# Repacking the rotary heads of a gated cross-attention kernel, two heads to a partition column

## The chip, the cores and the metric

The kernel runs on one core of a Trainium2 chip. The metric is the device time of one execution in microseconds (us), from repeated runs; a profiled execution gives the trace. The engines are TensorE (PE in the rows, with its weight loads as PEld), VectorE (DVE), ScalarE (ACT), GpSimd (POOL) and SyncE (SP), which here only issues DMA transfers.

## What is computed

Sixteen batches of 256 query rows of width 256 attend to 77 context rows, with 16 heads of 64 dims and rotary positions on queries and keys; a mixture of 8 experts with 2 per token follows. Cut to what matters:

```python
q = rope((layer_norm(ln(x)) @ Wq + bq).reshape(b, sq, 16, 64).transpose(0, 2, 1, 3))
k = rope((layer_norm(ctx) @ Wk + bk).reshape(b, sk, 16, 64).transpose(0, 2, 1, 3))
v = (layer_norm(ctx) @ Wv + bv).reshape(b, sk, 16, 64).transpose(0, 2, 1, 3)
attn = softmax(where(valid, q @ k.T / 8, -inf))
x = x + tanh(g_xattn) * ((attn @ v) @ Wo + bo)
top2, w = top_k(ln(x) @ gate, 2), softmax(of the two logits)
x = x + tanh(g_ffn) * sum(w * ((silu(xn @ w0) * (xn @ w1)) @ wo))
```

`rope` turns each pair of neighbouring dims (2i, 2i+1) by an angle that depends on the position and on i: every result needs the value itself times a cosine and its pair partner times a sine.

## The kernel before

Each matrix product of two operands is done as three products of 16-bit halves (`mm3`: high by high, high by low, low by high); a "hi" copy on ScalarE and a "lo" subtraction on VectorE or GpSimd make the halves.

Stage one is attention and routing. The work of a batch b is 8 units j = 0 to 7: unit j takes head group g = j // 2 (four heads) and row half t = j % 2. Every engine runs the same list of steps (b, j) in order and meets the others only through semaphores. The steps of batches 3 to 13 are a loop, the others are written out. In a step TensorE does the scores of unit n, the transposes of the weights of unit n-1, their product with v for n-2, the transpose of that output for n-3 and the output projection for n-4. For a unit VectorE takes the row maximum `nmx`, ScalarE the exponentials `e` and the copies `pTh` and `oTh`, and VectorE `pTl`, `rs`, `o` and `oTl`.

Queries, keys and values of the next batch are made in the same steps. Tables say at which step: `Q_AT` (groups 0 to 3 at j = 2, 4, 6 and 0), `K_AT` (halves at 3 and 7), `V_AT` (halves at 5 and 1). For a query group, step Q: TensorE projects it and ScalarE writes `qs` with the bias; Q+1: VectorE multiplies it by the cosines (`qt1`, L848), GpSimd its partner by the sines (`qt2`, shown as qt, L1115); Q+2: VectorE adds them (`qp`, L843); Q+3: ScalarE makes `qh`, GpSimd `ql` (L1127). Keys go likewise: `ks`; `kt1` on VectorE (L825) and `kt2` on GpSimd, then their sum `kp` on GpSimd; `kch` on ScalarE and `kcl` on GpSimd (both shown as kst); then four DMA transfers by SP place them in `kbd`.

A column block of Q holds one of the two dims of each pair: 4 heads by 32 pairs on 128 partitions, the partner in the other block (a = 0, 1) on the same partition. So the partner is read by reversing a dimension, and `kbd` is block diagonal with four heads of 77 columns, 308 wide (`GW`). The scores of a unit are six matmuls of 308 columns (two values of a, three products each).

Steps also hold a LayerNorm for the next input and one for the second half (`rstd`, a power on GpSimd, L1094 and L1097; its shift `nb` on VectorE, L797 and L819), the routing (`Mh` at j = 3, `prod` at j = 4, list records written by GpSimd at j = 7, 0, 1, 2), the split of the expert weights (`w0h`... on ScalarE at `HI_AT`, `w0l`... on GpSimd at `LO_AT`, L1131), and the residual: GpSimd adds the output bias `cx` to `xres` at j = 2 (L1120), VectorE adds the attention output at j = 3.

Stage two runs 71 tiles of 128 (token, expert) pairs in expert order, of which the last ones have no pairs: GpSimd gathers rows, PE does three products, and GpSimd adds the rows to the output in HBM by an indirect DMA with accumulation (L1165). A tile that starts another expert, or has no pairs, waits for the landing of the tile ahead (`turnp`, L1159).

## Time and profile before

| what | value |
|---|---|
| median of 3 runs | 959.97 us (958.65 to 963.37) |
| profiled execution | 958.22 us, its span 956.3 us |
| granted TensorE clock, mean | 0.974 of full speed |
| busy share of the span | PE 90%, PEld 69%, DVE 69%, ACT 62%, POOL 66% |

The span goes from the first to the last instruction of the profiled execution. In a timeline row the columns are start in us, length in us, engine, line, operation, tile written and tiles read, shapes, count, and in brackets the idle time ahead of it with what ended it. Lengths on one engine may overlap a little; the distance from start to start is what an instruction takes of its engine.

### The profile page before, as it was taken

To read this page: it belongs to the slowest core of one execution; us is meant where nothing else is said; L and a number is where in the kernel's file an instruction comes from. 1 tells how busy PE (TensorE), PEld (TensorE's weight loads), DVE (VectorE), ACT (ScalarE), POOL (GpSimd) and SP (SyncE) were. 2 spreads that over 40 slices of the span, in tenths; PEclk is the share of its full clock that TensorE was granted. 3 is DMA by queue.
4 is the path that set the end of the run, shared out by engine and by line. 5 is a ranking of instruction groups with operands and counts; after the bars stand their busy time and mean duration, and the time that the engine had idled before them with its cause. 6 is when DMAs were issued, how large, how long until landed. Compare 5 with 4: busy or idle time off the path is not lost. (4 is left out here: it accounts for less than half of the span.)

```text
span 956.3 us, 27002 instructions
## 1 busy us (share of the span) xinstructions
PE 864.4 (90%) x8022; PEld 659.4 (69%) x8023; DVE 661.6 (69%) x1751; ACT 592.9 (62%) x1655; POOL 634.0 (66%) x622
## 2 busy tenths in 40 slices
PE   6899998999999999999999998349999999999991
PEld 6678877778778778878878776326665666666660
DVE  4678899898998898899899999624443434434430
ACT  4478877878877877878878876224444444444440
POOL 2646667677768768767867765525667666667652
...
GB/s 233 67 22 84 64 72 57 63 51 74 62 67 59 63 90 33 67 88 32 76 79 32 70 74 26 39 53 121 127 123 128 120 127 122 121 131 127 121 118 34
DMA packets 169467, 79.28 MB, mean 83 GB/s; under 512 B 129674, under 2 KB 162146, under 8 KB 169410
## 3 DMA queue, kind: packets, MB, share of 16 engines
...
q14 instruction: 27, 0.22, 0.1%
...
## 5 line engine op out<-in xcount | busy, mean ns | idle before, releaser
L629 ACT ACTIVATE e<-bank,nmx 128x77 f32<-128x77 f32 x512 | 123.6, 326 | 87.0 <-DVE nmx L785 86.4
L1165 POOL DMA_INDIRECT out_dram<-wql,pair x71 | 112.7, 1587 | 68.8 <-issue 52.4
L1127 POOL TENSOR_TENSOR ql<-qp,qh 128x512 bf16<-128x512 f32 x64 | 78.9, 1233 | 70.8 <-ACT qh L666 69.9
L1115 POOL TENSOR_TENSOR qt<-qs,cst 128x512 f32<-128x512 f32 x64 | 83.1, 1298 | 52.9 <-ACT qs L704 41.2
L791 DVE TENSOR_TENSOR pTl<-bank,pTh 77x512 bf16<-77x512 f32 x128 | 86.9, 679 | 24.8 <-ACT pTh L621 24.5
L1153 POOL DMA_INDIRECT wkh<-xn_rows,pair x71 | 72.8, 1025 | 36.1 <-issue 19.8
L621 ACT ACTIVATE pTh<-bank 77x512 f16<-77x512 f32 x128 | 76.1, 594 | 18.3 <-PE bank L443 16.4
L443 PE MATMUL bank<-cst,e 128*77 128x128 f32 x512 | 77.8, 275 | 2.0 <-ACT e L629 2.0
L390 PE MATMUL bank<-kbd,qh 128*128 128x308 f16 x256 | 76.0, 297 | 2.2 <-DMA kbd<-kst 2.2
L390 PE MATMUL bank<-woh,oTh 128*128 128x256 f16 x256 | 69.7, 272 | 8.2 <-DVE xres L833 7.9
L1145 POOL DMA_INDIRECT pair_list<-rec,adr x64 | 65.7, 1026 | 16.0 <-issue 11.3
L391 PE MATMUL bank<-kbd,qh 128*128 128x308 bf16 x256 | 75.4, 295 | 0.0
L392 PE MATMUL bank<-kbd,ql 128*128 128x308 f16 x256 | 75.4, 295 | 0.0
L392 PE MATMUL bank<-xTh,wql 128*128 128x256 f16 x256 | 71.5, 279 | 0.0
L391 PE MATMUL bank<-xTl,wqh 128*128 128x256 bf16 x256 | 71.5, 279 | 0.0
L390 PE MATMUL bank<-xTh,wqh 128*128 128x256 f16 x256 | 71.5, 279 | 0.0
L392 PE MATMUL bank<-woh,oTl 128*128 128x256 f16 x256 | 69.8, 273 | 0.0
L391 PE MATMUL bank<-wol,oTh 128*128 128x256 bf16 x256 | 69.7, 272 | 0.0
L443 PEld LDWEIGHTS bank<-cst,e 128*77 128x77 f32 x512 | 62.2, 147 | 9.8 <-ACT e L629 5.6
L730 ACT ACTIVATE wql<-bank,pair 128x256 f32<-128x256 f32 x71 | 33.6, 473 | 54.4 <-PE bank L392 54.4
L390 PE MATMUL bank<-vh,pTh 77*128 77x65 f16 x512 | 60.2, 195 | 7.6 <-DVE o L807 7.6
L785 DVE TENSOR_REDUCE nmx<-bank 128x4 f32<-128x308 f32 x128 | 59.4, 464 | 8.0 <-PE bank L392 5.9
...
## 6 DMA issues: line engine op xcount, KB each, us to landing
stage<-in_L_ffn_w_kernel_dram SPq DMA_DIRECT2D x32, 256.0 KB
kbd<-kst SPq DMA_DIRECT2D x128, 38.5 KB
xin<-in_x_dram SPq DMA_DIRECT2D x16, 256.0 KB
stage<-in_L_ffn_wo_kernel_dram SPq DMA_DIRECT2D x16, 256.0 KB
xres<-in_x_dram SPq DMA_DIRECT2D x16, 256.0 KB
out_dram<-xres SPq DMA_DIRECT2D x16, 256.0 KB, 2.2
xn_rows<-xn SPq DMA_DIRECT2D x16, 256.0 KB, 2.2
...
```

Of the source, the lines that this page charges most:

```text
L390: nc.tensor.matmul(out_ap, lh, rh, start=first, stop=False, skip_group_check=not check)
L391: nc.tensor.matmul(out_ap, lh, rl, start=False, stop=False, skip_group_check=not check)
L392: return nc.tensor.matmul(out_ap, ll, rh, start=False, stop=last, skip_group_check=not check)
L443: last = nc.tensor.transpose(bT[0:SK, h * P:(h + 1) * P], e[:, jj % 2, h * SK:(h + 1) * SK], ident)
L621: nc.scalar.activation(pTh[:, jj % 2, :, :].rearrange("p h q -> p (h q)"), bT[0:SK, :], ACT.Copy).then_inc(s["pT_hi"], 1)
L629: last = nc.scalar.activation(e[:, j % 2, cols], bS[j % 2][:, cols], ACT.Exp, bias=nmx[:, j % 2, h:h + 1])
L791: V.tensor_tensor(pTl[:, jj % 2, :, :].rearrange("p h q -> p (h q)"), bT[0:SK, :], pTh[:, jj % 2, :, :].rearrange("p h q -> p (h q)"), ALU ...
L1115: Q.tensor_tensor(qt2[:, :, :], qs[:, ::-1, :], sines, ALU.mult).then_inc(s["qt2_done"], 1)
L1127: Q.tensor_tensor(ql[:, g, :, :], qp[:, :, :], qh[:, g, :, :], ALU.subtract).then_inc(s["q_ready"], 1)
L1145: nc.gpsimd.indirect_dma_start(list_dram.ap(), bass.IndirectOffsetOnAxis(adr[:, i:i + 1], 0), rec[:, i, :], None).then_inc(s["list_out"], 16)
L1153: Q.indirect_dma_start(xg[:, kk % 4, :], None, xn_dram.ap(), bass.IndirectOffsetOnAxis(pair[:, kk, 0:1], 0)).then_inc(s[f"gathered{kk % 4} ...
L1165: Q.indirect_dma_start(out, bass.IndirectOffsetOnAxis(pair[:, kk, 0:1], 0), yw[:, kk % 4, :], None, compute_op=ALU.add).then_inc(s[f"scatt ...
```

## The change

- A column block now holds both dims of each pair for two heads (2 dims by 2 heads by 32 pairs on 128 partitions). A partner then lies 64 partitions away. SP fetches it by two DMA transfers of 64 partitions each, per query group and key half, into `qsw` and `ksw` (two buffers each); GpSimd multiplies these by the sines. That product moves from step Q+1 to Q+2 for queries, and for keys to `K_TURN`.
- The scores are two pairs by three products of 154 columns (`PW`) instead of six of 308.
- The second key half is made at step 5 instead of 7 and the first value half at 7 instead of 5; key splits and placing stand at steps 5 and 1. The expert splits move (`HI_AT`, `LO_AT`), the records move by one step.
- The key bias comes from one matmul per half (`krow` by `kpick`), so that `ks` is one copy of 308 columns instead of four with a bias. The output bias comes from one matmul of 512 columns per batch (`sel` by `cxr`), so that the two additions on GpSimd go. Both rows are made at the start; sixteen small DMA transfers put the biases in the new order.
- The last batch has its own record buffers. Tiles of stage two run in reversed order, so the empty ones come first. A few buffers share memory.

```diff
--- before.py
+++ after.py
...
+        krow, kpick = sb("krow", [64, P], f16), sb("kpick", [64, 2 * G, SK], f16)
+        bqp, bkp = sb("bqp", [P, 2 * G], f32), sb("bkp", [P, 2 * G], f32)
         bqc, bkc, bvc = sb("bqc", [P, 2 * G], f32), sb("bkc", [P, 2 * G], f32), sb("bvc", [P, 2 * G], f32)
-        cx = sb("cx", [P, D], f32)
...
-        kbd, kst = sb("kbd", [P, 2, 2, 2, 2, GW], f16), sb("kst", [P, 2, 2, 2, SK], f16)
+        kbd, kst = sb("kbd", [P, 2, 2, 2, 2, PW], f16), sb("kst", [P, 2, 2, 2, SK], f16)
+        qsw, ksw = sb("qsw", [P, 2, 2, S], f32), sb("ksw", [P, 2, 2, 2, SK], f32)
...
-        K_AT = ((3, 1), (7, 1))
-        V_AT = ((5, 1), (1, 0))
+        K_AT = ((3, 1), (5, 1))
+        K_TURN, K_SPLIT, K_PLACE = ((5, 1), (7, 1)), ((5, 1), (1, 0)), ((5, 1), (1, 0))
+        V_AT = ((7, 1), (1, 0))
         X_AT, C_AT = (1, 1), (2, 1)
-        HI_AT, LO_AT, RECORDS_AT = (2, 4, 5), (3, 6, 6), {7: (0,), 0: (1,), 1: (2,), 2: (3,)}
+        HI_AT, LO_AT, RECORDS_AT = (2, 3, 4), (3, 4, 6), {7: (), 0: (0,), 1: (1,), 2: (2,), 3: (3,)}
...
-        P1 = {"G": -2, "V1": 0, "Tc": 1, "K0": 1, "R": -2, "V0": 1, "K1": 1}
+        P1 = {"G": -2, "V1": 0, "Tc": 1, "K0": 1, "R": -2, "K1": 1, "V0": 1}
...
+        def swap_halves(sp, to, frm, name):
+
+            for at in (0, P // 2):
+                sp.dma_start(to[at:at + P // 2, :], frm[P // 2 - at:P - at, :]).then_inc(s[name], 16)
...
+            for g, rel in due(b, j, Q_AT, 1):
+                c = b + rel
+                wait(sp, "p0_free", turn(P0, f"Q{g}", b, rel) + 1)
+                swap_halves(sp, qsw[:, g % 2, :, :].rearrange("p r s -> p (r s)"), qs[:, :, :].rearrange("p r s -> p (r s)"), "q_swapped")
+            for half, rel in due(b, j, K_AT, 1):
+                c = b + rel
+                wait(sp, "p1_free", turn(P1, f"K{half}", b, rel) + 1)
+                swap_halves(sp, ksw[:, half, :, :, :].rearrange("p g r k -> p (g r k)"), ks[:, :, :, :].rearrange("p g r k -> p (g r k)"), "k_swapped")
+            for half, rel in due(b, j, K_PLACE):
 
                 c = b + rel
                 wait(sp, "k_lo", c * 2 + half + 1)
-                for h in range(HG):
-                    rows = slice(h * 32, h * 32 + 32)
-                    sp.dma_start(kbd[rows, half, :, :, :, h * SK:(h + 1) * SK].rearrange("p w g a k -> p (w g a) k"),
+                for at in range(0, P, 32):
+                    rows, u = slice(at, at + 32), at // 32 % 2
+                    sp.dma_start(kbd[rows, half, :, :, :, u * SK:(u + 1) * SK].rearrange("p w g a k -> p (w g a) k"),
...
+            for n, to, frm in ((2, bqp, bqc), (3, bkp, bkc)):
+                sp.wait_ge(s["bias_ready"], n)
+                for a in range(2):
+                    for h in range(HG):
+                        at = a * 64 + (h % 2) * 32
+                        sp.dma_start(to[at:at + 32, h // 2::2], frm[h * 32:h * 32 + 32, a::2],
+                                     allow_slow_non_contiguous=True).then_inc(s["bias_put"], 16)
...
+            nc.tensor.matmul(bP1[:, 0:GW], krow[:, :], kpick[:, half * 4:half * 4 + 4, :].rearrange("p c k -> p (c k)"),
+                             start=True, stop=False, skip_group_check=True)
             for i in range(4):
                 g, a = 2 * half + i // 2, i % 2
                 for k in range(KC):
                     last = mm3(pe, bP1[:, i * SK:(i + 1) * SK], wkh[:, k, g, a, :], wkl[:, k, g, a, :],
-                               cTh[:, k, :], cTl[:, k, :], k == 0, k == KC - 1)
+                               cTh[:, k, :], cTl[:, k, :], False, k == KC - 1, check=False)
...
-                for a in range(2):
-                    last = mm3(pe, dst, qh[:, g, a, cols], ql[:, g, a, cols], kh[:, g // 2, g % 2, a, :], kl[:, g // 2, g % 2, a, :],
-                               False, a == 1, check=False)
+                for pr in range(2):
+                    last = mm3(pe, dst[:, pr * PW:(pr + 1) * PW], qh[:, g, pr, cols], ql[:, g, pr, cols],
+                               kh[:, g // 2, g % 2, pr, :], kl[:, g // 2, g % 2, pr, :], False, True, check=False)
...
+                    nc.tensor.matmul(bY[:, :], sel[:, :], cxr[:, :].unsqueeze(1).broadcast_to([P, T, D]), start=True, stop=False,
+                                     skip_group_check=True)
...
-            for half, rel in due(b, j, K_AT, 2):
+            for half, rel in due(b, j, K_SPLIT):
...
-                wait(act, "kt2_done", c * 2 + half)
-                for i in range(4):
-                    g, a = 2 * half + i // 2, i % 2
-                    last = nc.scalar.activation(ks[:, i // 2, a, :], bP1[:, i * SK:(i + 1) * SK], ACT.Identity,
-                                                bias=bkc[:, 2 * g + a:2 * g + a + 1])
-                last.then_inc(s["p1_free"], 1)
+                wait(act, "k_swapped", (c * 2 + half) * 2 * 16)
+                nc.scalar.activation(ks[:, :, :, :].rearrange("p g a k -> p (g a k)"), bP1[:, 0:GW], ACT.Copy).then_inc(s["p1_free"], 1)
             for g, rel in due(b, j, Q_AT):
                 c = b + rel
                 wait(act, "p0_full", turn(P0, f"Q{g}", b, rel) + 1)
                 wait(act, "qt1_done", c * G + g)
-                wait(act, "qt2_done", c * G + g)
+                wait(act, "q_swapped", (c * G + g) * 2 * 16)
                 for a in range(2):
                     last = nc.scalar.activation(qs[:, a, :], bP0[:, a * S:(a + 1) * S], ACT.Identity,
-                                                bias=bqc[:, 2 * g + a:2 * g + a + 1])
+                                                bias=bqp[:, 2 * g + a:2 * g + a + 1])
...
-                wait(dve, "xc_done", b * T)
+                wait(dve, "xres_in", b * 16)
...
-            wait(dve, "list_out", c * 16 * T * TOPK)
+            if not which:
+                wait(dve, "list_out", c * 16 * T * TOPK)
...
+            V.memset(kcol, 0.0).then_inc(s["krow_col"], 1)
+            dve.wait_ge(s["bias_put"], 256)
+            V.tensor_copy(khead, bkp[:, :]).then_inc(s["krow_col"], 1)
+            dve.wait_ge(s["krow_col"], 2)
+            V.tensor_copy(kcol[:, 0:8], khead).then_inc(s["krow_col"], 1)
+            V.tensor_tensor(krest, bkp[:, :], khead, ALU.subtract).then_inc(s["krow_col"], 1)
+            dve.wait_ge(s["krow_col"], 4)
+            V.tensor_scalar(kcol[:, 32:40], krest, 2048.0, None, ALU.mult).then_inc(s["krow_col"], 1)
+            V.tensor_copy(kpick[0:32, :, :], cst[0:32, C_ID:C_ID + 8].unsqueeze(2).broadcast_to([32, 8, SK])).then_inc(s["krow_ready"], 1)
+            V.tensor_scalar(kpick[32:64, :, :], cst[32:64, C_ID + 32:C_ID + 40].unsqueeze(2).broadcast_to([32, 8, SK]), 2.0 ** -11, None,
+                            ALU.mult).then_inc(s["krow_ready"], 1)
+            dve.wait_ge(s["krow_ps"], 1)
+            V.tensor_copy(krow[:, :], bT[0:64, 0:P]).then_inc(s["krow_ready"], 1)
...
-            link(V.tensor_scalar(tabe[:, :], etf[:, :], float(NE - 1), float(KC), ALU.min, ALU.mult))
-            link(V.tensor_tensor(tabc[:, :], clf[:, :], jcol, ALU.add))
+            link(V.tensor_scalar(tabe[:, :], etf[:, ::-1], float(NE - 1), float(KC), ALU.min, ALU.mult))
+            link(V.tensor_tensor(tabc[:, :], clf[:, ::-1], cst[:, C_J:C_J + TILES][:, ::-1], ALU.add))
             new, old = slice(1, TILES), slice(0, TILES - 1)
-            link(V.tensor_tensor(firstf[:, new], etf[0:1, new], etf[0:1, old], ALU.subtract))
-            link(V.tensor_tensor(firstf[:, new], firstf[:, new], cmpb[0:1, old, NE - 1], ALU.add))
+            etr, padr = etf[0:1, :][:, ::-1], cmpb[0:1, :, NE - 1][:, ::-1]
+            link(V.tensor_tensor(firstf[:, new], etr[:, old], etr[:, new], ALU.subtract))
+            link(V.tensor_tensor(firstf[:, new], firstf[:, new], padr[:, new], ALU.add))
...
-            for half, rel in due(b, j, K_AT, 1):
-                c = b + rel
-                wait(pool, "p1_free", turn(P1, f"K{half}", b, rel) + 1)
+            for g, rel in due(b, j, Q_AT, 2):
+                c = b + rel
+                wait(pool, "q_swapped", (c * G + g + 1) * 2 * 16)
+                wait(pool, "qp_done", c * G + g)
+                Q.tensor_tensor(qt2[:, :, :], qsw[:, g % 2, :, :], sines.unsqueeze(1).broadcast_to([P, 2, S]), ALU.mult).then_inc(s["qt2_done"], 1)
+            for half, rel in due(b, j, K_TURN):
+                c = b + rel
+                wait(pool, "k_swapped", (c * 2 + half + 1) * 2 * 16)
                 wait(pool, "kp_done", c * 2 + half)
-                Q.tensor_tensor(kt2[:, :, :, :], ks[:, :, ::-1, :], sines[:, :, 0:SK].unsqueeze(1).broadcast_to([P, 2, 2, SK]),
-                                ALU.mult).then_inc(s["kt2_done"], 1)
-            for half, rel in due(b, j, K_AT, 1):
+                Q.tensor_tensor(kt2[:, :, :, :].rearrange("p g a k -> p (g a) k"), ksw[:, half, :, :, :].rearrange("p g a k -> p (g a) k"),
...
-            for g, rel in due(b, j, Q_AT, 1):
-                c = b + rel
-                wait(pool, "p0_free", turn(P0, f"Q{g}", b, rel) + 1)
-                wait(pool, "qp_done", c * G + g)
-                Q.tensor_tensor(qt2[:, :, :], qs[:, ::-1, :], sines, ALU.mult).then_inc(s["qt2_done"], 1)
-            if j == 2 and has(b - 1):
-
-                wait(pool, "xres_in", b * 16)
-                for t in range(T):
-                    Q.tensor_tensor(xres[:, t, :], xres[:, t, :], cx[:, :], ALU.add).then_inc(s["xc_done"], 1)
...
+            for half, rel in due(b, j, K_SPLIT):
...
```

## Rows read from the trace of the kernel before

**Rows 1.** Busy time by engine, the periodic stretch of stage one (columns named in the first line).

```profile
core 0: us, PE busy (x) PEld busy (x) DVE busy (x) ACT busy (x) POOL busy (x), PEclk, DMA share, GB/s
...
122.89:582.96 460.07, 435.23 (x4931) 365.83 (x4928) 421.78 (x1206) 361.02 (x1099) 341.19 (x324) 1.00 0.23 63
```

**Rows 2.** Groups of instructions, 122.89 to 582.96 us: VectorE's row maximum.

```profile
L785 DVE TENSOR_REDUCE nmx<-bank 128x4 f32<-128x308 f32 x104 | 48.2, 463 | 2.2 <-issue 2.2
```

**Rows 3.** Timeline of VectorE, 300 to 337 us.

```profile
301.11 0.45 DVE L785 TENSOR_REDUCE nmx<-bank 128x4 f32<-128x308 f32 x1
...
303.64 1.07 DVE L918 TENSOR_TENSOR Mh<-oh 128x16 f16<-128x16 f32 x1
...
305.29 1.05 DVE L848 TENSOR_TENSOR qt<-qs,cst 128x512 f32<-128x512 f32 x1
...
308.38 0.47 DVE L825 TENSOR_TENSOR kt<-ks,cst 128x308 f32<-128x308 f32 x1
...
309.75 0.68 DVE L843 TENSOR_TENSOR qp<-qt 128x512 f32<-128x512 f32 x1
...
314.31 0.68 DVE L868 TENSOR_TENSOR vl<-bank,vh 77x512 bf16<-77x512 f32 x1
...
315.90 1.03 DVE L797 SCALAR_TENSOR_TENSOR nb<-mv,rstd 128x2 f32<-128x2 f32 x1
...
322.10 0.74 DVE L887 BATCH_NORM_STATS2 st<-xin 128x6 f32<-128x256 f32 x2
...
328.98 0.69 DVE L791 TENSOR_TENSOR pTl<-bank,pTh 77x512 bf16<-77x512 f32 x1 [1.24 <-ACT pTh L621]
```

**Rows 4.** Timeline of GpSimd, 300 to 337 us.

```profile
303.52 1.15 POOL L1127 TENSOR_TENSOR ql<-qp,qh 128x512 bf16<-128x512 f32 x1 [0.18 <-ACT qh L666]
...
315.05 0.72 POOL L1097 TENSOR_TENSOR rstd<-vv,mhalf 128x2 f32<-128x2 f32 x1
315.76 1.15 POOL L1131 TENSOR_TENSOR w1l<-stage,w1h 128x512 f32 x1
...
333.05 0.99 POOL L1145 DMA_INDIRECT pair_list<-rec,adr  x1 [0.15 <-issue]
334.06 1.87 POOL L1120 TENSOR_TENSOR xres<-xres,cx 128x256 f32<-128x256 f32 x2
```

**Rows 5.** Timeline of ScalarE, 300 to 337 us.

```profile
313.00 0.60 ACT L679 ACTIVATE vh<-bank 77x512 f16<-77x512 f32 x1
...
321.99 1.01 ACT L695 ACTIVATE ks<-bank,bkc 128x77 f32<-128x77 f32 x4
...
326.17 0.84 ACT L704 ACTIVATE qs<-bank,bqc 128x256 f32<-128x256 f32 x2 [0.53 <-PE bank L392]
...
331.41 0.48 ACT L687 ACTIVATE kst<-kp 128x308 f16<-128x308 f32 x1
```

**Rows 6.** Timeline of TensorE, 300 to 337 us.

```profile
311.66 0.29 PE L390 MATMUL bank<-kbd,qh 128*128 128x308 f16 x1
...
312.06 0.30 PE L390 MATMUL bank<-kbd,qh 128*128 128x308 f16 x1
```

**Rows 7.** DMA issues: line, engine, KB each, median us from issue to landing.

```profile
out_dram<-xres SPq DMA_DIRECT2D x16, 256.0 KB, 2.2
```

**Rows 8.** Timelines of the start, 0 to 75 us: VectorE, ScalarE, SyncE, TensorE.

```profile
23.87 0.16 DVE L998 TENSOR_TENSOR bkc<-bkc,bank 128x8 f32<-128x8 f32 x1 [3.62 <-PE bank L574]
...
29.34 0.97 ACT L695 ACTIVATE ks<-bank,bkc 128x77 f32<-128x77 f32 x4 [1.71 <-PE bank L392]
...
36.74 2.73 SPq L255 DMA_DIRECT2D kbd<-kst  x4
...
41.19 0.41 PE L390 MATMUL bank<-kbd,qh 128*128 128x308 f16 x1 [1.33 <-DMA kbd<-kst]
```

**Rows 9.** Timelines of the end, 925 to 957 us: ScalarE, GpSimd.

```profile
938.01 0.47 ACT L730 ACTIVATE wql<-bank,pair 128x256 f32<-128x256 f32 x1 [1.46 <-PE bank L392]
...
946.90 0.18 POOL L1159 TENSOR_TENSOR turnp<-mhalf 1x1 f32<-1x1 f32 x1 [2.23 <-DMA out_dram<-wql,pair]
947.84 1.56 POOL L1165 DMA_INDIRECT out_dram<-wql,pair  x1 [0.75 <-issue]
```

More of the change, by code:

```diff
@@ L23 @@
 GW = HG * SK
+PW = 2 * SK
 VW = DH + 1
@@ L583, in _ @@
             pe.wait_ge(s["w_lo"], 4 * KC)
-            run_first(pe, tensor_step, (-1, 2), (-1, 4))
+            run_first(pe, tensor_step, (-1, 2), (-1, 2))
+            pe.wait_ge(s["krow_col"], 5)
+            nc.tensor.transpose(bT[0:64, 0:P], kcol, ident).then_inc(s["krow_ps"], 1)
+            pe.wait_ge(s["krow_ready"], 3)
+            run_first(pe, tensor_step, (-1, 3), (-1, 4))
             pe.wait_ge(s["w_lo"], 5 * KC)
@@ L648, in scalar_step @@
                 nc.scalar.activation(x2T[:, :, :, :].rearrange("p t k q -> p (t k q)"), bP0[:, :], ACT.Copy).then_inc(s["p0_free"], 1)
-            if j in HI_AT and has(b):
-                i = HI_AT.index(j)
-                wait(act, "w_in", b * 48 + 48)
-                nc.scalar.activation(expert(i, b, 0), stage[:, i, :], ACT.Copy).then_inc(s["wsplit_hi"], 1)
+            for i, at in enumerate(HI_AT):
+                if j == at and has(b):
+                    wait(act, "w_in", b * 48 + 48)
+                    nc.scalar.activation(expert(i, b, 0), stage[:, i, :], ACT.Copy).then_inc(s["wsplit_hi"], 1)
             if j == 3 and has(b - 2):
@@ L680, in scalar_step @@
                                      ACT.Copy).then_inc(s["v_hi"], 1)
-            for half, rel in due(b, j, K_AT, 2):
+            for half, rel in due(b, j, K_SPLIT):
                 c = b + rel
                 wait(act, "kp_done", c * 2 + half + 1)
-                wait(act, "k_placed", (c * 2 + half) * HG * 16)
+                wait(act, "k_placed", (c * 2 + half) * 4 * 16)
                 wait(act, "scores_done", (c - 1) * U + 4 * half + 4)
@@ L744, in _ @@
                 act.wait_ge(s[name], 16)
-                r = raw.rearrange("p (k g q a) -> p k g a q", k=KC, g=G, a=2)
+                r = raw.rearrange("p (k c u i a) -> p k a c u i", k=KC, u=2, i=32, a=2)
+                h = hi[:, :, :, :, :].rearrange("p k g r (a u i) -> p k a (g r) u i", a=2, i=32)
                 for k in range(KC):
-                    nc.scalar.activation(hi[:, k], r[:, k], ACT.Copy, scale=g[:, k:k + 1]).then_inc(s["w_hi"], 1)
+                    for a in range(2):
+                        last = nc.scalar.activation(h[:, k, a], r[:, k, a], ACT.Copy, scale=g[:, k:k + 1])
+                    last.then_inc(s["w_hi"], 1)
             act.wait_ge(s["wv_in"], 16)
@@ L935, in route_places @@
             V, c = nc.vector, b - 2
+            which = int(isinstance(c, int) and c == B - 1)
+            rec, adr = rec2[:, which], adr2[:, which]
             wait(dve, "route2", c * NR2 + 4)
             V.tensor_reduce(rk[:, :, :].rearrange("p t s -> p (t s)"), prod[:, :, :, :].rearrange("p t s n -> p (t s) n"), AX.X, ALU.add).then_inc(s["route2"], 1)
-            wait(dve, "list_out", c * 16 * T * TOPK)
+            if not which:
+                wait(dve, "list_out", c * 16 * T * TOPK)
             wts = rec[:, :, 1].bitcast(f32).rearrange("p (t s) -> p t s", s=TOPK)
@@ L977, in _ @@
                 dve.wait_ge(s[name], 16)
-                r = raw.rearrange("p (k g q a) -> p k g a q", k=KC, g=G, a=2)
+                r = raw.rearrange("p (k c u i a) -> p k a c u i", k=KC, u=2, i=32, a=2)
+                h, l = (w[:, :, :, :, :].rearrange("p k g r (a u i) -> p k a (g r) u i", a=2, i=32) for w in (hi, lo))
                 for k in range(KC):
@@ L1084, in records_due @@
                 return tuple(range(T * TOPK)) if isinstance(b, int) and b >= B else RECORDS_AT[7]
-            if j in (0, 1, 2) and has(b - 3) and not (isinstance(b, int) and b - 1 >= B):
+            if j in (0, 1, 2, 3) and has(b - 3) and not (isinstance(b, int) and b - 1 >= B):
                 return RECORDS_AT[j]
@@ L1131, in gpsimd_step @@
                     Q.tensor_tensor(expert(i, b, 1), stage[:, i, :], expert(i, b, 0), ALU.subtract).then_inc(s["wsplit"], 1)
-            for half, rel in due(b, j, K_AT, 2):
+            for half, rel in due(b, j, K_SPLIT):
                 c = b + rel
@@ L1136, in gpsimd_step, with store_records @@
                 Q.tensor_tensor(kcl[:, :, :, :], kp[:, :, :, :], kch[:, :, :, :], ALU.subtract).then_inc(s["k_lo"], 1)
+            if j == 7 and has(b - 2) and not due(b, j, Q_AT, 3):
+                wait(pool, "route2", (b - 1) * NR2)
             if rows := records_due(b, j):
-                if j == 7 and not due(b, j, Q_AT, 3):
-                    wait(pool, "route2", (b - 1) * NR2)
-                store_records(rows)
-        def store_records(which):
+                store_records(rows, b - 2 if j == 7 else b - 3)
+        def store_records(which, c):
+            last = int(isinstance(c, int) and c == B - 1)
+            rec, adr = rec2[:, last], adr2[:, last]
             for i in which:
```

63 lines of the change are left out of this document (42 added, 21 removed).

## The prediction

> **What bounds the kernel now.** I read the busy time by stretch first, then the groups of VectorE, then one batch on each engine in the timelines, and last the start and the end. From 122.89 to 582.96 us stage one repeats itself batch by batch. There TensorE is busy 435 of 460 us, VectorE 422, ScalarE 361, GpSimd 341 [rows 1]. So two engines are nearly full, and a saving on one alone need not show. The row maximum of VectorE stands 104 times in this stretch [rows 2]; a batch has 8, so it is 13 batches of 35.4 us each. On VectorE I looked for idle time: in one batch the only large gap is the 1.24 us ahead of `pTl` at 328.98, which waits for ScalarE [rows 3]. What else is lost hides inside instructions. `Mh` has 16 elements and lasts 1.07 us; it ends at 304.71, with GpSimd's `ql`, which ends at 304.67 [rows 3, 4]. `nb` has two elements, starts at 315.90 after `rstd` has ended, lasts 1.03 us and ends at 316.93, while the expert split `w1l`, which GpSimd began at once behind `rstd`, ends at 316.91 [rows 3, 4]. `qt` at 305.29 needs 1.05 us where `qp` at 309.75 needs 0.68 [rows 3]. An operation of VectorE with all its inputs in SBUF waits here for GpSimd's running one to end.
>
> The Trainium skill (SBUF — State Buffer, "Who interferes with whom") says it as a rule: a VectorE instruction with two SBUF inputs and a GpSimd instruction that reads SBUF exclude each other, and the first to start keeps the port for its whole length. By that rule `qp` would lose a whole `w1l` wherever GpSimd begins one between `qt2` and `qp`; without it the sum below would be some 13 us lower. The `nb` row agrees with the rule.
>
> So in stage one VectorE and its order against GpSimd set the pace, with TensorE close behind; stage two is outside the change except at its ends.
>
> **What the change removes for TensorE.** Two score matmuls of 308 columns three apart start at 311.66 and 312.06 [rows 6], 0.133 us each. Half the columns save at most half, 0.067, times 48 a batch: 3.2 us (at least nothing, if a fixed part ruled). It adds two key-bias matmuls of 308 columns and one of 512, about 0.13, 0.13 and 0.22 by their columns. Net 2.7 us a batch less for TensorE. I take none of it as gain by itself, since VectorE does the same instructions as before; what TensorE's speed can end is the 0.53 us that ScalarE waits at 326.17 [rows 5].
>
> **Stage one, step by step, a batch.** Times are the start-to-start distances of these rows; j is the step.
>
> Steps 3 and 4: +0.7. `w1h` (0.5 of ScalarE) now precedes `qh`, so `ql` starts 2.9 instead of 2.4 (303.52 less 301.11) after the row maximum of step 3. `Mh` then runs ahead of it: -0.9. `qt1` of group 0 meets `ql` instead: it would start at 3.3 and gets the port at 4.1: +0.4 more than it loses now. On GpSimd follow, in order, `w0l` (1.15, delayed by `qt1` to end at 5.7), a record (1.0 and 0.15 of waiting, to 6.8) and only then `qt2` of group 0 (1.27, `kt1` ahead of it, to 8.4). Until now this product was made a step earlier, with a step to spare; now `qp` stands right behind it. By its order in VectorE's queue `qp` would start at about 8.1 (309.75 less 301.11, and 0.5 less by what `Mh` and `qt1` gain); it waits for `qt2` and then, as `nb` does now, for the `w1l` that GpSimd starts at once (1.15 [rows 4], to 9.5). So the row maximum of step 5 comes 9.95 after that of step 3 instead of 9.24. Bounds: -0.9 if nothing holds `qp`, +1.5 if the port is lost twice.
>
> Steps 5 and 6: +0.4. `vl` (0.6, at 314.31) leaves step 5. But `nb` of step 6 is tied to GpSimd: `ql`, `kcl`, `rstd`, and what GpSimd starts behind it; that chain hardly moves, and behind `rstd` now stands `qt2` (1.27) where `w1l` (1.15) stood. So the 0.6 goes into waiting for `rstd`. `kt1` of the second half (0.39, row at 308.38) moves here: +0.4. Bounds -0.6 and +0.9.
>
> Step 7: +1.1. `vl` comes in ahead of the statistics that start at 322.10 (+0.6), and waits for `vh`: ScalarE makes `vh` where `ks` stood, from 321.99, and it lasts 0.60 [rows 5], so `vl` starts near 322.6 (+0.5). Bounds +0.6 and +1.3.
>
> Steps 0 and 1: -0.8. ScalarE paces them: exponentials, `qs`, input normalization, `pTh`. Its 0.53 wait goes, and `nb` of step 0 is no longer behind a key product (0.26). `kt1` leaves step 0, which only lengthens the wait for `pTh`. Bounds -1.5 and 0.
>
> Step 2: +0.7. `kch` on ScalarE (331.41), `kcl`, the record (333.05, to 334.04) keep their place. Then GpSimd added the bias (334.06, 1.87), now it makes `qt2` of group 3, to 335.3. VectorE's `qp`, which started at 334.4, waits for that: its follower starts at 336.0 instead of 335.3. Bounds -0.3 and +1.0.
>
> Together 0.7 + 0.4 + 1.1 - 0.8 + 0.7 = 2.1 a batch, times 13: **+27 us**.
>
> The exchange itself I cost at nothing. A transfer of 256 KB lands 2.2 us after its issue [rows 7]; one exchange moves 128 KB twice, is issued in the step after its projection and is read a step later, 3 us or more. The cover is SP's queue: the second key half is exchanged behind the four placings of the first (2.7 us for four [rows 8]), so it lands about 0.5 us into step 7, ahead of its use. Were it 2 us later, `ql` of step 7 and `qt2` of step 0 would slip with it and cost up to 1 us a batch. The four key copies that become one save ScalarE 0.5 twice, off the path. The two bias additions leave GpSimd (1.87); that is already in step 2. The records move onto steps 0 to 3, which is in steps 2 and 4.
>
> **The start: +5.** The key bias is ready at 24.0 on VectorE [rows 8]. Then come eight small transfers, between 0.4 and 0.7 each to issue by the 2.73 for four in the same rows, and a landing of 2.2 or so: 30.3. Seven small VectorE operations, a transpose and the copy of `krow`: 2 us more. The first key products could start at 27.5 (`ks` at 29.34), now near 32.5. The exchange adds 3; half a microsecond in `ks` and about 3 of slack between `kp` and SP's placing at 36.74 pay for it. So the first scores, which waited for the placing until 41.19, start at about 46. Bounds +2 and +8. The extra work of the first projection (ScalarE waits for all sixteen transfers) stands within this.
>
> **The end: -8.6.** The last four scatters each wait for the landing of the one ahead (`turnp` at 946.90), and the last starts at 947.84, though its rows were ready at 938.01 + 0.47 [rows 9]. With the empty tiles first the last tile has pairs of the same expert as the one ahead and no such wait: it starts 0.75 after its rows, at 939.2. The first five tiles wait in turn by a fixed rule already, so the empty ones cost nothing there. Bounds -9 and -4. The separate record buffers save nothing measurable; in the trace that wait is over when it is reached.
>
> **Sum.** 956.3 + 27 + 5 - 8.6 = 979.7 for the span. The execution takes 1.9 more than its span and the median of the runs is 1.75 above it: 981.6 and 983.4. I forecast **983 us**, slower.
>
> **Rivals.**
> - *GpSimd in time, faster* (0.2). If `qt2` ends before VectorE reaches `qp` in steps 2 and 4 and no split gets between, steps 3 and 4 give -0.9, step 2 -0.3, the others -0.8, 0 and +0.6: -1.4 a batch, -18, and with start and end 938. For it: GpSimd has 119 of 460 us free and loses 1.87 a batch of work. Against it: `ql` stands ahead of `qt2` and waits for a copy that ScalarE makes late. It decides where `qt2` of group 0 ends within 8.1 us of the row maximum of step 3. If TensorE were the bound, 2.7 a batch would give 921; the 0.5 us of wait at 326.17 is all that the trace has for that.
> - *Gain and waits cancel* (0.1): nothing in stage one, 956.
> - *Starved port or late exchange* (0.1): one microsecond a batch more, 996 and above.
> - The forecast: 0.6, by itself 965 to 995.
>
> The measurement can tell 0.5%, 955.2 to 964.8. Faster 0.2, same 0.1, slower 0.7. The range for 8 in 10 is 945 to 998; it leaves out the better part of the fast rival and the tail of the slow one.
>
> **What would show it.** VectorE's row maxima near 37.2 us a batch apart; `qp` of steps 2 and 4 with idle time ahead, ended by GpSimd's `qt2`, and longer than 0.68 in step 4; `vl` waiting for `vh` in step 7; score matmuls 0.07 apart with TensorE idle some 6 us a batch; the first scores near 46; the last scatter one microsecond behind its rows. I am wrong if `qt2` is ready when `qp` is reached: then the rows show VectorE without those gaps and a batch under 35.

## The result, and the profile of the kernel after

The changed kernel takes 1015.4 us (median of 4 runs, 1013.6 to 1018.0) against 959.4 (4 runs, 958.7 to 963.4): ratio 1.057, 95% interval 1.054 to 1.061. It is slower, as forecast, but by 56 us where 23 were forecast, and outside the range. The profiled execution has a span of 1014.2 us, 57.9 more than before. One of the four executions in experiment 5 was slow as a whole, 1230.4 us at a granted TensorE clock of 0.65, and is left out of the number there.

I split the 57.9 at four marks that both timelines show: VectorE's first and last row maximum, the last rows of the expert stage on ScalarE, and the end.

| stretch | before | after | difference | forecast |
|---|---|---|---|---|
| start to the first row maximum | 42.9 | 51.3 | +8.4 | +5 |
| first to last row maximum | 553.6 | 608.8 | +55.3 | +27 |
| last row maximum to the last rows | 341.5 | 344.6 | +3.1 | 0 |
| last rows to the end | 18.3 | 9.5 | -8.8 | -8.6 |

So nearly all of it lies in stage one. There a settled batch lasts 39.29 us instead of 35.08; both are sums of eight distances between row maxima of VectorE:

| step | 0 | 1 | 2 | 3 | 4 | 5 | 6 | 7 |
|---|---|---|---|---|---|---|---|---|
| before | 3.54 | 5.04 | 3.88 | 5.16 | 4.09 | 4.55 | 4.49 | 4.33 |
| after | 2.95 | 4.96 | 4.61 | 4.58 | **7.23** | 4.48 | 5.01 | 5.47 |

Busy time of the engines in ten batches of the kernel after, and in step 5 of two of its batches; it answers to [rows 1]:

```profile
core 0: us, PE busy (x) PEld busy (x) DVE busy (x) ACT busy (x) POOL busy (x), PEclk, DMA share, GB/s
...
170.78:564.60 393.82, 334.44 (x3823) 277.41 (x3821) 349.15 (x941) 262.70 (x791) 251.38 (x231) 0.97 0.37 92
...
305.12:309.60 4.48, 3.49 (x42) 3.09 (x41) 4.20 (x13) 2.89 (x9) 2.14 (x2) 1.00 0.00 0
...
344.41:348.89 4.48, 4.48 (x48) 3.98 (x46) 4.21 (x13) 2.89 (x9) 2.14 (x2) 0.72 0.00 0
```

TensorE is now busy 33.4 of 39.4 us a batch and its granted clock falls at times. That does not lengthen this step: it lasts 4.48 us at full clock (2.4 GHz) and at 0.72 on average, where the first 2.1 us ran at 0.50 (1.2 GHz). VectorE counts 34.9 us of busy time a batch, 2.5 more than before, with nearly the same instructions. The extra time is inside them. VectorE and GpSimd around step 4 of one batch, and further rows of VectorE that answer to [rows 3, 4]:

```profile
291.84 0.69 DVE L881 TENSOR_TENSOR qp<-qt 128x512 f32<-128x512 f32 x1 [0.93 <-POOL qt L1164]
...
296.63 1.34 DVE L886 TENSOR_TENSOR qt<-qs,cst 128x512 f32<-128x512 f32 x1
297.89 0.47 DVE L823 TENSOR_REDUCE nmx<-bank 128x4 f32<-128x308 f32 x1
...
300.01 2.92 DVE L863 TENSOR_TENSOR kt<-ks,cst 128x308 f32<-128x308 f32 x1
...
302.95 0.65 DVE L965 TENSOR_SCALAR den<-ed 128x2 f32<-128x2 f32 x1
...
303.79 0.81 DVE L969 TENSOR_TENSOR prod<-oh,pos 128x32 f32<-128x32 f32 x1
304.52 0.68 DVE L881 TENSOR_TENSOR qp<-qt 128x512 f32<-128x512 f32 x1
305.12 0.47 DVE L823 TENSOR_REDUCE nmx<-bank 128x4 f32<-128x308 f32 x1
...
308.90 0.79 DVE L898 TENSOR_SCALAR vv<-mv 128x2 f32<-128x2 f32 x1
...
310.62 1.13 DVE L835 SCALAR_TENSOR_TENSOR nb<-mv,rstd 128x2 f32<-128x2 f32 x1
...
317.85 0.69 DVE L906 TENSOR_TENSOR vl<-bank,vh 77x512 bf16<-77x512 f32 x1 [0.34 <-ACT vh L718]
```

```profile
297.39 1.60 POOL L1188 TENSOR_TENSOR w0l<-stage,w0h 128x512 f32 x1
299.14 0.99 POOL L1204 DMA_INDIRECT pair_list<-rec,adr  x1 [0.15 <-issue]
300.16 1.28 POOL L1164 TENSOR_TENSOR qt<-qsw,cst 128x512 f32<-128x512 f32 x1
301.39 1.16 POOL L1188 TENSOR_TENSOR w1l<-stage,w1h 128x512 f32 x1
302.50 1.07 POOL L1169 TENSOR_TENSOR kt<-ksw,cst 128x308 f32<-128x308 f32 x1
303.70 0.84 POOL L1177 TENSOR_TENSOR kp<-kt 128x308 f32<-128x308 f32 x1
...
308.89 0.77 POOL L1193 TENSOR_TENSOR kst<-kp,kst 128x308 bf16<-128x308 f32 x1
```

The key product `kt1` took 0.47 before [rows 3]. Now it starts at 300.01 and ends at 302.93, 0.38 after `w1l`: it stood through all of `qt2` and all of `w1l`, and came in ahead of `kt2` (shown as kt on GpSimd; 1.07 where it takes 0.78 elsewhere). Then `den` (two elements; 0.16 before) and `prod` (0.63 before) lose again, to `kt2` and `kp`. `qp` starts at 304.52 with no wait, `qt2` long done.

The start and the end, for [rows 8] and [rows 9]; the engine stands in each line:

```profile
25.79 5.11 SPq L397 DMA_DIRECT2D bkp<-bkc  x8
...
32.15 0.17 DVE L1069 CAST xn<-bkp 128x8 f16<-128x8 f32 x1 [4.91 <-DMA bkp<-bkc]
...
34.48 0.41 PE L434 MATMUL bank<-kpick,krow 64*128 64x308 f16 x1 [1.20 <-DVE cTl L910]
...
36.60 0.43 ACT L732 ACTIVATE ks<-bank 128x308 f32<-128x308 f32 x1 [3.43 <-PE bank L422]
...
48.86 0.33 PE L420 MATMUL bank<-kbd,qh 128*128 128x154 f16 x1
...
49.10 2.27 DVE L1084 TENSOR_TENSOR wol<-w1l,woh 128x2048 bf16<-128x2048 f32 x1
...
1004.74 0.47 ACT L765 ACTIVATE wql<-bank,pair 128x256 f32<-128x256 f32 x1 [2.58 <-PE bank L422]
...
1005.49 1.56 POOL L1224 DMA_INDIRECT out_dram<-wql,pair  x1 [0.93 <-ACT wql L765]
```

The last scatter starts 0.75 after its rows, as forecast. The first scores come at 48.86 instead of 46.

### The profile page after: what moved, and what is told of

It is laid out like the page before. It is cut to its first block, busy times and chain, and to the rows that moved or that the text cites. A ratio compares the mean times of both kernels' runs of the same rounds, so it can differ in the third digit from the quotient of the medians.

```text
span 1014.2 us, 27236 instructions
## 1 busy us (share of the span) xinstructions
PE 864.1 (85%) x8071; PEld 654.0 (64%) x8072; DVE 694.8 (69%) x1762; ACT 569.7 (56%) x1563; POOL 613.6 (61%) x594
## 4 chain that ended last, share of the span: by engine, by line
PE 32%; issue 24%; DVE 16%; POOL 10%; ACT 8%; DMA 2%; DVEq 1%; ACTq 1%; SPq 0%; POOLq 0%
PE bank L420 4%; PE bank L421 4%; PE bank L422 4%; ACT e L669 4%; PE bank L582 3%; POOL qt L1164 3%; PE bank L583 3%; PE bank L584 3%; PE bank L587 3%; PE bank L585 3%; PE bank L586 3%; DVE nmx L823 3%; POOL pair_list L1204 3%; POOL ql L1184 2%; ACT oTh L676 2%
## 5 line engine op out<-in xcount | busy, mean ns | idle before, releaser
L1184 POOL TENSOR_TENSOR ql<-qp,qh 128x512 bf16<-128x512 f32 x64 | 84.5, 1321 | 151.2 <-ACT qh L705 151.2
L475 PE MATMUL bank<-cst,e 128*77 128x128 f32 x512 | 83.9, 288 | 19.0 <-ACT e L669 18.0
L1212 POOL DMA_INDIRECT wkh<-xn_rows,pair x71 | 76.5, 1077 | 37.1 <-issue 18.9
L1164 POOL TENSOR_TENSOR qt<-qsw,cst 128x512 f32<-128x512 f32 x64 | 81.7, 1276 | 26.8 <-DMA qsw<-qs 26.1
L1204 POOL DMA_INDIRECT pair_list<-rec,adr x64 | 71.0, 1109 | 17.1 <-issue 11.3
L475 PEld LDWEIGHTS bank<-cst,e 128*77 128x77 f32 x512 | 58.2, 154 | 29.3 <-ACT e L669 29.0
L851 DVE TENSOR_TENSOR oTl<-bank,oTh 128x256 bf16<-128x256 f32 x128 | 54.0, 422 | 14.7 <-ACT oTh L676 13.8
L1000 DVE TENSOR_TENSOR qt<-qs,bank 128x512 f32<-128x512 f32 x36 | 24.8, 688 | 57.1 <-ACT qs L759 57.1
L420 PE MATMUL bank<-kbd,qh 128*128 128x154 f16 x256 | 57.4, 238 | 6.8 <-DMA kbd<-kst 6.8
```

What stands on the lines that cost most here:

```text
L420: nc.tensor.matmul(out_ap, lh, rh, start=first, stop=False, skip_group_check=not check)
L475: last = nc.tensor.transpose(bT[0:SK, h * P:(h + 1) * P], e[:, jj % 2, h * SK:(h + 1) * SK], ident)
L1164: Q.tensor_tensor(qt2[:, :, :], qsw[:, g % 2, :, :], sines.unsqueeze(1).broadcast_to([P, 2, S]), ALU.mult).then_inc(s["qt2_done"], 1)
L1184: Q.tensor_tensor(ql[:, g, :, :], qp[:, :, :], qh[:, g, :, :], ALU.subtract).then_inc(s["q_ready"], 1)
L1204: nc.gpsimd.indirect_dma_start(list_dram.ap(), bass.IndirectOffsetOnAxis(adr[:, i:i + 1], 0), rec[:, i, :], None).then_inc(s["list_out"], 16)
```

## The experiments

Each time is the median beside that of the kernel before on the same chip (960 to 961 us in all of them).

**1. Is it the port in step 4?** Theory: the 3.1 us that step 4 gained are `kt1`, and what stands behind it, waiting for the SBUF port. Rival: GpSimd's chain in front of `qp`.

```
 for g, rel in due(b, j, Q_AT, 2):        # GpSimd, qt2
+    if j == 4:
+        wait(pool, "kt1_done", c * 2 + 1)
```

> The changed kernel with one wait added: the query product on GpSimd in step 4 (qt2 of group 0) starts only when VectorE's key product kt1 of that step has ended. Theory, the port: in the changed kernel kt1 of step 4 is ready beside qt2, loses to it and to the split w1l that follows without a gap (2.92 us for a product of 0.47); this is the 1.85 us a batch that the forecast lacked in steps 3 and 4. With kt1 ahead it takes about 0.5, qt2 and w1l end 0.4 later, and the sum qp follows behind them: step 4 shrinks from 7.23 to between 5.6 and 6.6, a batch from 39.3 to 37.7 to 38.7, the execution to 993 to 1007 us. Rival, GpSimd's chain: step 4 lasts as long as it does because qp needs qt2 and what stands behind it, and the length of kt1 is only waiting that would be spent anyway; then qt2 0.4 later costs, and the time stays at 1015 or goes to 1021.

Measured 994.8 us (993.0 to 997.2), ratio 1.035 (1.032 to 1.038); step 4 5.53, a batch 37.58, every other step unchanged to 0.01. A wait added takes 20.6 us away. VectorE, then GpSimd, in step 4 of this run:

```profile
295.23 0.47 DVE L863 TENSOR_TENSOR kt<-ks,cst 128x308 f32<-128x308 f32 x1
...
296.05 1.05 DVE L969 TENSOR_TENSOR prod<-oh,pos 128x32 f32<-128x32 f32 x1
297.14 1.57 DVE L881 TENSOR_TENSOR qp<-qt 128x512 f32<-128x512 f32 x1
...
295.79 1.26 POOL L1166 TENSOR_TENSOR qt<-qsw,cst 128x512 f32<-128x512 f32 x1 [0.44 <-DVE kt L863]
297.02 1.15 POOL L1190 TENSOR_TENSOR w1l<-stage,w1h 128x512 f32 x1
```

`kt1` takes 0.47 again. `qp` now ends behind `w1l`, which is what the prediction had described for this step, and steps 3 and 4 together last 10.11 where it had put 9.95. The rival is out.

**2 and 3. The split elsewhere.**

```
-HI_AT, LO_AT = (2, 3, 4), (3, 4, 6)
+w1l in step 5 behind kp, waiting for qp            (first run)
+HI_AT, LO_AT = (2, 4, 5), (3, 6, 6)                (second run)
```

> The changed kernel with the expert split w1l taken from step 4 and put into step 5 on GpSimd, behind kp and behind a wait for VectorE's sum qp, so that it runs while VectorE reads PSUM. By the port theory kt1 then loses to qt2 alone, or to qt2 and the key product kt2 that now follows it: 1.4 to 2.2 us instead of 2.92, and qp meets no split: step 4 from 7.23 to between 5.7 and 6.5, a batch 38.0 to 38.6, the execution 996 to 1005. By the rival (GpSimd's chain) the split is work that GpSimd has to do in either place, and the time stays within 5 us of 1015.

> The changed kernel with the expert copies and splits in the steps of the kernel before (copies in steps 2, 4, 5; splits in 3, 6, 6). By the port theory step 4 gains as in the run before, to between 5.7 and 6.5, but in step 6 two splits stand behind rstd and qt2, where nb and the sum of step 6 run: up to 1.15 is lost there again. Between 37.9 and 39.3 a batch, 993 to 1015 us, with step 4 shorter and step 6 longer. By the rival that GpSimd's load as a whole sets the pace, no step is shorter without the same loss elsewhere and the time stays at 1015.

Measured 1001.9 (ratio 1.041, 1.038 to 1.044) and 1003.1 (1.044, 1.041 to 1.046), both within what the port theory gave. In the first, step 4 is 6.14: `kt1` loses `qt2` alone, and comes in ahead of `kt2`:

```profile
296.85 1.83 DVE L863 TENSOR_TENSOR kt<-ks,cst 128x308 f32<-128x308 f32 x1
...
297.00 1.28 POOL L1164 TENSOR_TENSOR qt<-qsw,cst 128x512 f32<-128x512 f32 x1
298.23 1.08 POOL L1169 TENSOR_TENSOR kt<-ksw,cst 128x308 f32<-128x308 f32 x1
```

In the second, step 4 falls to 4.83, below what I had expected, and step 5 to 3.95, while step 3 rises to 5.17 and step 6 to 6.55, 1.54 more where I had expected at most 1.15: what was won in one place is partly lost where the splits now stand.

**4. The port kept free for `kt1` and `qp` in step 4.**

```
 qt2 of step 4: +wait kt1_done;  kt2 of the first half: +wait qp_done;  w1l in step 5 behind kp
```

> The changed kernel with the port kept free for VectorE through step 4: GpSimd's qt2 of group 0 waits for kt1, its key product kt2 of the first half waits for the sum qp, and the split w1l stands behind kp in step 5. With kt1 first alone the run before still shows prod (1.05 instead of 0.16) held by qt2, and qp (1.57 instead of 0.68) held by w1l. By the port theory qp now waits for nothing behind qt2: step 4 from 5.53 in that run to about 4.6, a batch from 37.6 to 36.7, the execution 980 to 985 us. Rival: GpSimd then comes late with kp and ql of step 5 (it has kt2, kp and w1l to do between qp and the copy qh), and what step 4 gains steps 5 and 6 lose: 992 to 998.

Measured 1002.4 (ratio 1.043, 1.039 to 1.047): the rival, and more than its 992 to 998. Step 4 is 4.64, as the port theory said, though `prod` still loses to `qt2` (1.05). But step 5 rises to 5.35, and step 7 from 5.47 to between 5.68 and 7.05, another length in each batch. GpSimd's work, moved back, meets `qt1` of step 5 (1.55 us beside `w1l`, where the changed kernel has 0.68).

**5 to 7. Why `kt1` loses twice.** Three small changes: work ahead of `kt1`; the routing's ranks ahead of it; more waits ahead of `w1l`.

```
+for at in range(0, 8, 2): V.memset(spare[:, at:at + 2], 0.0)   # VectorE, ahead of kt1 in step 4
```
```
+route_ranks(dve, b) ahead of kt1 in step 4, in place of behind it
```
```
+for more in ("qp_done", "q_ready", "q_hi"): wait(pool, more, b * G + 1)   # GpSimd, ahead of w1l
```

> The changed kernel with work added: four clearings of two columns each (about 0.06 us each by the shortest rows of the profile) on VectorE ahead of kt1 in step 4, nothing taken away. In the changed kernel kt1 and qt2 begin within 0.15 us of each other (300.01 and 300.16), and kt1 is passed by qt2 and by w1l as well. If that is a matter of the moment (a near tie), kt1 that comes 0.25 later is held by qt2 alone, as in the run with the split taken away (1.83 there): step 4 gets shorter by 0.7 to 1.1 although it does more, 1000 to 1006 us. If GpSimd's chain of instructions without a gap always passes a waiting VectorE, kt1 goes on losing to both, and the time is 1015 to 1020.

> The changed kernel with two groups of VectorE instructions exchanged in step 4, nothing added or removed: the five small operations of the routing ranks (pos to prod) stand ahead of kt1. In the run with the clearings kt1 began at 299.96, ahead of qt2 at 300.06 as before, so that run didn't move it. Now prod is the first operation that meets qt2 (by some 0.25 us after its start, as in the run with kt1 first, where it came through at qt2's end), and kt1 meets w1l. By the port theory VectorE loses qt2 and w1l still, but den and prod no longer lose kt2 and kp on top: step 4 from 7.23 to 5.7 to 6.2, 998 to 1005 us. By GpSimd's chain as the cause no order of VectorE's own work helps, and the time stays at 1015.

> The changed kernel with three waits ahead of w1l in step 4 that are satisfied long before, so that GpSimd takes a little longer from qt2 to w1l and does nothing else differently. The key product kt2, which has one wait more than w1l, lets a held VectorE operation in ahead of it, w1l doesn't. If the pause between two GpSimd operations decides, kt1 now comes in behind qt2: 1.4 to 1.9 us instead of 2.92, step 4 6.1 to 6.6, 998 to 1006 us. If it doesn't decide, step 4 stays at 7.23 and the time at 1015.

The first gave 1014.7 (three runs, 1013.5 to 1021.1; ratio 1.059, 1.052 to 1.066) with step 4 at 7.23; the clearings take no time that shows, and `kt1` begins at 299.96 against `qt2` at 300.06, so the run didn't shift the meeting and decides nothing. The exchange gave 1005.9 (1.048, 1.046 to 1.050), just above the port theory's 998 to 1005: step 4 is 6.36 where 5.7 to 6.2 was expected, and now `den` is the one that stands through both:

```profile
295.97 2.54 DVE L965 TENSOR_SCALAR den<-ed 128x2 f32<-128x2 f32 x1
```

The waits gave 1015.8 (two runs), step 4 7.23, `kt1` 2.93. But `w1l` starts 1.23 after `qt2` with them as without, so they made no longer pause, and this run doesn't test one. What lets a held operation in ahead of `kt2` and not ahead of `w1l` stays open.

**8. The tiles reversed, alone, in the kernel before.**

```
-link(V.tensor_scalar(tabe[:, :], etf[:, :], ...))
+link(V.tensor_scalar(tabe[:, :], etf[:, ::-1], ...))    # and tabc, firstf alike
```

> The kernel before with one part of the change alone: the tiles of the expert stage in reversed order, the empty ones first. By the forecast of the end the last scatter no longer waits for the landing of the one ahead and starts 0.75 us behind its rows instead of 9.4: 8.6 us less, 950.8. The changed kernel shows 9.46 us from the last rows to the end instead of 18.29, which gives 8.8. Rival: the order of the tiles also costs within the stage (from its first to its last rows the changed kernel needs 290.8 us, the one before 288.9), then 2 us of it are lost again: 952.6.

Measured 951.5 (950.6 to 952.0), ratio 0.989 (0.987 to 0.992): 9.6 us less. It is the one run faster than both kernels, and the part of the change worth keeping. ScalarE's last rows and GpSimd's last scatter:

```profile
940.11 0.47 ACT L730 ACTIVATE wql<-bank,pair 128x256 f32<-128x256 f32 x1 [3.51 <-PE bank L392]
...
940.86 1.56 POOL L1166 DMA_INDIRECT out_dram<-wql,pair  x1 [0.88 <-ACT wql L730]
```

**9. The bias transfers on two queues.**

```
-for n, to, frm in ((2, bqp, bqc), (3, bkp, bkc)): ...   # SyncE
+put_bias(sp, 3, bkp, bkc);  put_bias(act, 2, bqp, bqc)  # SyncE and ScalarE
```

> The changed kernel with the eight small transfers of the query bias issued by ScalarE instead of SyncE, so that the eight of the key bias no longer stand behind them (SP issues them at 25.79 though the bias is ready at 23.9, and VectorE waits for their landing at 32.15). By the sum of the start the key bias lands 1.9 us earlier, and with it krow, the key products, the placing and the first scores: first row maximum at 49.4 instead of 51.3, the execution 1.9 us less. Rival: the first scores wait for the query or for the weights instead, and nothing moves.

Measured 1015.0 (two runs). The first row maximum comes at 50.06 instead of 51.30, the key bias at 31.12 instead of 32.15: 1.2 of the 1.9, since the eight transfers themselves take 5.5 us. In the other runs of the changed kernel the first row maximum comes at 51.05 to 51.73. In the median 1.2 can't be told from no change.

**10. The exchange by one transfer.**

```
-for at in (0, P // 2): sp.dma_start(to[at:at + P // 2, :], frm[P // 2 - at:P - at, :])
+sp.dma_start(to[:, :], frm[:, :])
```

> The changed kernel with each exchange of rotary partners made by one transfer of all 128 rows in place of two of 64 rows; the halves are not exchanged, so each row gets itself as its partner. SyncE issues 96 transfers fewer (0.55 us each), and each partner tile lands some 0.5 us sooner. By the forecast the exchange costs nothing, and the time stays within 4 us of 1015. Rival, a late exchange: where GpSimd waits for the second key half (2.35 us in step 7) or for a query, the time would come out 0.5 us a batch or more lower, 1000 to 1008.

Measured 1016.5 (ratio 1.060, 1.057 to 1.063), each settled step as in the changed kernel to 0.01, though GpSimd waits 1.79 instead of 2.35 for the second key half. The exchange is hidden; a late exchange is out.

**11 to 13. The same cause in the kernel before.** With the tiles reversed, GpSimd's splits or `ql` yield to VectorE.

```
 w1l, w2l of step 6:  +wait route2                    (run 11)
 as run 11;  ql of step 3:  +wait qt1_done            (run 12)
 w1l of step 6: +wait ln2_shift;  w2l: +wait qp_done  (run 13)
```

> The kernel before with its tiles reversed (951.5 us) and one wait more: the expert splits w1l and w2l of step 6 on GpSimd start only when VectorE has made the routing's places in that step. By the port theory nb (1.03, of which it needs some 0.2) and qp (0.84 instead of 0.68) of step 6 are no longer held: step 6 from 4.49 to 3.5, a batch from 35.1 to 34.1, 936 to 940 us. Rival: TensorE is busy 33.5 of 35.1 us a batch and takes over as the bound, or the splits come late for GpSimd's next product; then 945 to 952.

> As the run with the splits behind the routing, and besides ql of step 3 waits until VectorE has made Mh and qt1 of that step (1.07 and 1.05 in the profile before, of which they need 0.17 and 0.68). By the port theory alone step 3 goes from 5.16 to 4.0 and a batch to 33.0. But TensorE has 33.5 us of work a batch: by the rows it should stop the gain at 33.5 to 34.0, 928 to 936 us. Rival: ql made 1.5 us later keeps w0l, kt2 and kp waiting and the loss moves to step 4: the time of the run beside it, or 3 to 5 us above.

> The kernel before with its tiles reversed (951.5 us), and in step 6 the split w1l waits for nb alone, the split w2l for the sum qp of that step. Splits that wait for the whole routing began 2.76 us late and made GpSimd late with rstd of the next step: steps 0 and 1 lost 1.0 and 1.8 where step 6 had won 0.9. Here w1l begins 0.3 us later than in the kernel before and w2l 1.1 later, and qt2 behind them had 1.08 of waiting in the kernel before. If that slack covers it, nb costs 0.2 instead of 1.03, step 6 falls from 4.49 to about 3.9 and steps 0 and 1 stay: 942 to 946 us. If any lateness of GpSimd comes back in steps 0 and 1, 951 to 958.

Measured 966.6, 963.0 and 972.1 against 951.5: all slower. The held instructions are freed as expected (`nb` 0.16 instead of 1.03; step 6 3.62 in run 11, step 3 3.89 in run 12), but not step 6 of run 13: it rises to 4.87, for `qp` and an instruction of the routing now meet the two splits (1.01 and 1.08). And step 1 rises from 5.04 to 6.81 in all three: VectorE reaches `qt1` there at another moment of GpSimd's chain. In run 13 it takes 2.97 instead of 0.68, through the rest of `qt2`, all of `ql` and all of the key split:

```profile
301.12 2.97 DVE L848 TENSOR_TENSOR qt<-qs,cst 128x512 f32<-128x512 f32 x1
```

Step 0 in runs 11 and 12, and step 4 in run 12, lose 1.0 besides. My expectation had looked only at waits.

**14 and 15. TensorE's saving, alone.** The kernel before with half the columns in its score matmuls; then with a wait that keeps `qt1` of step 1 ahead of `qt2`.

```
-mm3(pe, dst, qh[:, g, a, cols], ..., kh[:, g // 2, g % 2, a, :], ...)
+mm3(pe, dst[:, half], qh[:, g, a, cols], ..., kh[:, g // 2, g % 2, a, half], ...)
```
```
+if j == 1: wait(pool, "qt1_done", c * G + g + 1)   # GpSimd, ahead of qt2
```

> The kernel before with half of the columns in each score matmul and nothing else changed: each of the two groups of 128 rows writes only its own half of the 308 columns, so half of each score's sum is left out. This is the saving of the change for TensorE alone, 3.2 us a batch by the rows. If TensorE bounds the kernel before, it gives up to 45 us (915 to 930). By the forecast it ends at most the 0.53 that ScalarE waits in step 0, and the latency of the scores where VectorE waits for them: 951 to 960.

> The kernel before with half of the columns in each score matmul (half of each score's sum left out, as in the run before), and besides GpSimd's query product qt2 of step 1 waits for VectorE's qt1. In the run with half columns alone VectorE reached qt1 of step 1 some 0.5 us sooner against GpSimd, lost qt2's rest and the whole ql (2.18 us instead of 0.68), and the batch became longer (35.9 instead of 35.1). If that is the whole of it, qt1 takes 0.68 again, step 1 falls from 6.10 to 4.6 and the batch to 34.4 to 34.6: 943 to 952 us against 963, and the saving of TensorE is worth 0.5 to 0.7 us a batch. Rival: something else lengthens step 1 (TensorE's clock, or GpSimd as a whole), then 958 to 965.

Measured 963.1 (ratio 1.003, 1.002 to 1.005), above both expectations: less work on TensorE did not make the execution faster. The first two batches are shorter, 33.58 and 30.45 us instead of 34.96 and 32.34; a settled one is longer, 35.88 instead of 35.08. There steps 1 and 2 changed, from 5.04 and 3.88 to 6.10 and 3.58, and the others by 0.01 at most. VectorE and GpSimd in step 1:

```profile
293.41 2.18 DVE L849 TENSOR_TENSOR qt<-qs,cst 128x512 f32<-128x512 f32 x1
...
292.63 1.28 POOL L1116 TENSOR_TENSOR qt<-qs,cst 128x512 f32<-128x512 f32 x1
293.86 1.16 POOL L1128 TENSOR_TENSOR ql<-qp,qh 128x512 bf16<-128x512 f32 x1
```

With the wait, step 1 falls to 4.68 as expected, and the time rises to 991.9 (1.033, 1.030 to 1.036): step 3 goes from 5.17 to 7.99, for `idxf`, 16 elements, now meets three GpSimd operations in a row:

```profile
311.95 3.79 DVE L912 CAST idxf<-i 128x4 f32<-128x4 uint32 x1
...
312.15 1.28 POOL L1118 TENSOR_TENSOR qt<-qs,cst 128x512 f32<-128x512 f32 x1
313.38 1.15 POOL L1130 TENSOR_TENSOR ql<-qp,qh 128x512 bf16<-128x512 f32 x1
314.49 1.14 POOL L1134 TENSOR_TENSOR w0l<-stage,w0h 128x512 f32 x1
```

Steps 4 and 5 besides come out at another length in each batch, 4.08 to 4.83 and 4.68 to 5.38. So what the saving would be worth with the port left alone is still not measured.

## Why the prediction missed

The direction was right, and so was the kind of loss, VectorE waiting for the port behind GpSimd. In the step that failed, other instructions lost than the one it named. By its own steps:

- **Steps 3 and 4, forecast +0.7, measured +2.56. This is the step that failed.** It put `kt1` ahead of `qt2` ("`kt1` ahead of it, to 8.4") and let only `qp` lose, to `w1l`. In the trace `kt1` starts 0.15 ahead of `qt2`, still loses to it, and then to `w1l` as well; `den` and `prod` lose to `kt2` and `kp`. GpSimd came about as put: `qt2` ends 8.12 after the row maximum of step 3 (8.4 was forecast) and `w1l` 9.23 (9.5). It is VectorE that reached `qp` at 11.2 instead of 8.1. Even the upper bound, +1.5 for a port lost twice, was too low, since it counted the losses of one instruction alone. The part in step 3 was better: `Mh` is free and `qt1` takes 1.34, step 3 -0.58. The 1.86 missing a batch, 13 times, make 24 of the 34.5 us by which the span misses its forecast. Experiment 1 shows that `kt1` against `qt2` and `w1l` causes 1.70 of the step; experiments 2 and 3 agree.
- **Steps 5 and 6, forecast +0.4, measured +0.45.** The sum holds, but one part of it by luck. The 0.6 of `vl` did not go into waiting for `rstd`: step 5 is only 0.07 shorter because `vv`, ahead of `rstd`, takes 0.79 instead of 0.26 beside GpSimd's key split (kst). `nb` takes 1.13 behind `rstd`, about as before (1.03), and `kt1` adds its time to step 6.
- **Step 7, forecast +1.1, measured +1.14.** `vl` waits for `vh`, 0.34.
- **Steps 0 and 1, forecast -0.8, measured -0.67.** ScalarE's wait ahead of `qs` is gone and `nb` takes 0.15 instead of 0.43, as put; the wait for `pTh` was to grow and is 1.16 instead of 1.24.
- **Step 2, forecast +0.7, measured +0.73.** `qp` waits 0.93 for `qt2`, the idle time that was named. The one named for step 4 isn't there.
- **The exchange, nothing:** holds (experiment 10).
- **TensorE's saving, nothing by itself:** score matmuls start 0.067 apart in a settled batch, and TensorE is idle 5.9 us of it. It bounds nothing in a settled batch. Experiment 14 adds what the prediction lacked: a faster TensorE moves VectorE against GpSimd and so can cost.
- **The start, forecast +5, measured +8.4 to the first row maximum.** The key bias lands at 32.15, not 30.3: its transfers stood behind the eight of the query bias (25.79 instead of 24) and take 0.64 each. So the first key product starts at 34.48 instead of 32.5. Experiment 9 gives back 1.2. The rest lies further on: `ks` to the first scores takes 12.26, against 11.85 before and some 11.7 by the forecast, and the row maximum then stands behind `wol` on VectorE, 2.44 after the first scores instead of 1.73. No run separates these.
- **The end, forecast -8.6, measured -8.8;** alone -9.6 (experiment 8).
- **The transition, forecast 0, measured +3.1.** 1.9 of it lie within the 71 tiles (290.8 us after, 288.9 before); over profiled runs with the same order of tiles that stretch was between 287.8 and 292.5, so I take it for scatter. The remaining 1.1 I can't tell from it.

The prediction named the Trainium skill (SBUF — State Buffer, "Who interferes with whom") for the port. That the loser stands for the whole of the other's instruction, the rows bear out: 1.83 for `kt1` against `qt2` alone. Where it stood through two or three, as `kt1` in the changed kernel, the rows show more than one instruction's length, and they decide. That whoever issues first has the port can't be read from starts: `kt1` lost at 300.01 against 300.16, and in run 15 `idxf` at 311.95 against 312.15. In both, GpSimd was still in a list record (`pair_list`, until 300.13 and 312.11) when VectorE's instruction began; whether that counts is not shown, and `qp` at 283.14 took its usual 0.69 beside such a record.
